# Waits added ahead of GpSimd's scatters and gathers in a graph network kernel

**Trace summary.** The page is one execution under the profiler, slowest core; times in us unless marked ns, Lnnn a source line. Parts: engine busy times, 40 slices in busy tenths (PEclk is TensorE's granted clock), DMA queues, the critical chain, the costliest instruction groups (busy, mean ns, idle before and its releaser), DMA issues.

```text
span 5198.0 us, 141187 instructions
## 1 busy us (share of the span) xinstructions
PE 4303.1 (83%) x50439; PEld 4197.1 (81%) x50440; DVE 4023.0 (77%) x7714; ACT 2695.5 (52%) x6900; POOL 3268.4 (63%) x2584
## 2 busy tenths in 40 slices
PE   1146566565999999979999999899999989898898
PEld 1146566465999999979999997799999969898896
DVE  6178888535777777769888887888888888787787
ACT  1079999734777777764333434433333353333334
POOL 0178888877777772007677773677766647676672
PEclk7567777677999999989999999999999999999999
DMA  9954444585777775448888886788888858787784
GB/s 115 322 165 163 162 164 160 191 264 182 251 251 249 251 247 176 154 134 269 266 270 278 276 273 203 226 282 281 263 264 266 259 167 273 249 273 247 249 270 142
DMA packets 665206, 1188.18 MB, mean 229 GB/s; under 512 B 152026, under 2 KB 489772, under 8 KB 664764
## 3 DMA queue, kind: packets, MB, share of 16 engines
q1 hardware_dynamic: 440732, 833.33, 50.4%
q10 hardware_dynamic: 142848, 181.89, 11.7%
q0 software_dynamic: 81184, 166.43, 10.4%
HBM read 966.87 MB, written 214.44 MB: 227 GB/s over the span
## 4 chain that ended last, share of the span: by engine, by line
PE 67%; POOL 16%; issue 6%; SPq 4%; DVE 4%; DMA 2%; ACT 1%; DVEq 0%; POOLq 0%; PEld 0%; PEldq 0%
PE ps L1683 23%; PE ps L1669 16%; POOL attr_by_slot L658 15%; PE ps L1599 11%; PE ps L1586 9%; PE ps L1693 6%; SPq L497 1%; POOL unit_x L699 1%; PE ps L1736 1%; DMA h_rows<-att 1%; SPq L512 0%; DVE bn L1481 0%; PE ps L1738 0%; DMA gy<-in_edge_attr,gidx 0%; DVE unit_x L1351 0%
## 5 line engine op out<-in xcount | busy, mean ns | idle before, releaser
L699 POOL DMA_INDIRECT unit_x<-gin_rows,unit_src x1449 | 1804.9, 1246 | 738.4 <-issue 448.2
L658 POOL DMA_INDIRECT attr_by_slot<-abuf,ridx x1080 | 1404.7, 1301 | 518.1 <-issue 327.4
L1683 PE MATMUL ps<-dst_hot,sums 128*128 128x128 f32 x10584 | 1544.1, 287 | 13.2 <-ACT sums L901 8.8
L901 ACT ACTIVATE sums<-sums 128x512 f32<-128x512 f32 x1512 | 831.6, 572 | 1364.9 <-DVE sums L1374 1356.7
L1683 PEld LDWEIGHTS ps<-dst_hot,sums 128*128 128x128 f32 x10584 | 1335.1, 196 | 15.9 <-ACT sums L901 13.1
L1669 PE MATMUL ps<-x_parts,src_turned 128*128 128x128 bf16 x15876 | 1168.3, 223 | 160.1 <-issue 124.0
L1669 PEld LDWEIGHTS ps<-x_parts,src_turned 128*128 128x128 bf16 x15876 | 1044.2, 101 | 187.3 <-issue 170.6
L1374 DVE TENSOR_TENSOR sums<-ps,sums 128x512 f32<-128x512 f32 x1512 | 905.5, 616 | 329.3 <-PE ps L1669 311.0
L1366 DVE TENSOR_TENSOR dst_hot<-iota_one,dl_slot 128x896 f32<-128x896 f32 x756 | 819.4, 1084 | 0.0
L810 ACT ACTIVATE val<-ps,val 128x128 f32<-128x128 f32 x2597 | 720.0, 376 | 182.3 <-DVE val L1217 182.3
L1599 PE MATMUL ps<-val,src_hot 128*128 128x129 f32 x5194 | 697.1, 284 | 0.8 <-DVE sums L1157 0.3
(11 more groups left out here) (239 smaller groups left out, 4393.5 us busy)
## 6 DMA issues: line engine op xcount, KB each, us to landing
sums<-attr_by_slot SPq DMA_DIRECT2D x756, 448.0 KB
src_turned<-rows_by_group SPq DMA_DIRECT2D x756, 224.0 KB
turned_hot<-rows_by_block ACTq DMA_DIRECT2D x392, 384.0 KB
attr_by_slot<-zeros SPq DMA_DIRECT2D x36, 3136.0 KB, 16.5
unit_attr<-in_edge_attr SPq DMA_DIRECT2D x204, 448.0 KB
abuf<-in_edge_attr SPq DMA_DIRECT2D x72, 960.0 KB, 6.6
unit_x<-gin_rows,unit_src POOLq DMA_INDIRECT x1449
attr_by_slot<-abuf,ridx POOLq DMA_INDIRECT x1080
```

Of the source, the lines that this page charges most:

```text
L658: pool.indirect_dma_start(out=attr_table, out_offset=bass.IndirectOffsetOnAxis(ap=ridx[:, g, t0 + t:t0 + t + 1], axis=0), in_=abuf[:, k % ...
L699: pool.indirect_dma_start(out=unit_x[:, k % 2, t, :], out_offset=None, in_=gin_rows[n], in_offset=bass.IndirectOffsetOnAxis(ap=unit_src[:, ...
L901: act.activation(attr[:, first:first + tiles, :], attr[:, first:first + tiles, :], ACT.Relu).then_inc(s_msg, 1)
L1683: ins = pe.matmul(ps[:, 7, 0:WINDOW], attr[:, b, :], dst_hot[:, c % HOTS, b % G_TILES, :], start=(b == 0), stop=(b == BLOCKS - 1))
```

**Starting point.**

- time, median of 3 runs: 5196.2 us (5187.14 to 5198.23)
- profiled execution: 5199.7 us, span 5198.0 us
- PE, TensorE matmul: 4303.1 us busy (83%)
- DVE, VectorE: 4023.0 us (77%)
- ACT, ScalarE: 2695.5 us (52%)
- POOL, GpSimd: 3268.4 us (63%)
- L699, gathers of the units: 1449 times, 1246 ns each
- L658, scatters of the attributes: 1080 times, 1301 ns each

**Computes.**

```python
h = relu(layernorm(x))                                  # 6250 nodes x 128
x = x + gat(h, W, a, edge_weight, edges)                # one attention layer, 200000 edges
x_in = relu(layernorm(x))
for i in range(3):                                      # three layers
    msg = relu(x_in[src] + edge_attr)                   # 200000 x 128, edge_attr is 102 MB
    aggr = segment_sum(msg, dst)
    h = relu(bn((x_in + aggr) @ W1[i] + b1[i]))
    x_in = bn(h @ W2[i] + b2[i])                        # relu except in the last layer
return x + x_in
```

**Patch.** Ahead of half k of the first 34, GpSimd waits until `k * 3 // 2` groups are sorted and kept. In the other halves each single scatter waits for a chunk of the attention, three scatters to two chunks. In the layers gather t of a unit waits for one more summed half than gather t - 1.

```diff
+PACE = 3, 2
...
                 if k % 2 == 0 and g % FILL == 0:
                     pool.wait_ge(s_fill[g // FILL], 16 * min(FILL, BUCKETS - g))
+                if k < LOADS_THEN:
+
+                    pool.wait_ge(s_rowc, k * PACE[0] // PACE[1])
                 for t in range(n):
+                    if k >= LOADS_THEN:
+
+                        chunks = ((k - LOADS_THEN) * HALF_T + t) * PACE[1] // PACE[0]
+                        pool.wait_ge(s_added, A_CHUNKS * LEFT_AT + chunks + A_SLOTS)
                     pool.indirect_dma_start(
                         out=attr_table, out_offset=bass.IndirectOffsetOnAxis(ap=ridx[:, g, t0 + t:t0 + t + 1], axis=0),
                         in_=abuf[:, k % 2, t, :], in_offset=None).then_inc(s_scat[k % 2], 16)
...
                         u = unit(i, k)
                         pool.wait_ge(s_uraw, n * UNITS + u - 1 + 2)
                         for t in range(tiles_of(i, k)):
+
+                            pool.wait_ge(s_used, max(0, G_HALVES * BUCKETS * n + BY_UNIT * (R_UNITS * i + k - 2) + ADD_AT + t) + G_HALVES)
                             pool.indirect_dma_start(out=unit_x[:, k % 2, t, :], out_offset=None, in_=gin_rows[n],
                                                     in_offset=bass.IndirectOffsetOnAxis(ap=unit_src[:, u, t:t + 1], axis=0)).then_inc(s_ug[k % 2], 16)
```

**Effect.** New time over old: 1.0045, so close to no change.

The changed kernel takes 5217.54 us, as the median of 10 runs (5208.76 to 5224.8), against 5196.2 us before (11 runs beside it). The ratio is 1.0045, with a 95% interval of 1.0033 to 1.0056: 23 us slower, between 17 and 29. The profiled execution took 5210.81 us, with a span of 5209.1 us.

What follows compares the result with a forecast made beforehand. The sort was taken as bound by ScalarE with GpSimd's scatters beside it, the attention's later blocks and layers by TensorE. 5196 + 31 = 5227 us, shaded to 5224 us, range 5185 to 5245.

Steps and rivals of the forecast that it cites:

- The stall that takes every delay: Before the left-over gathers: nothing spare, other engines already wait 46 to 51 us; the delay lengthens this stall one for one.
- The size of the delay: Start of the sort: half 2 starts 53 us late, leaving 24 scatters more at 1.26 us each, about 31 us.
- run 30: Not a run's label but a duration: half 1 of the scatters, from about 312 us, was to take about 30 us.
- The other waits for groups: Later halves in the sort: a half takes 33 us against its pace of 21, so waits cost nothing, win nothing back.
- The attention: After the left-over gathers: TensorE full with or without scatters, which end near 2215 us, before the layers; no gain, no loss.
- The layers: Gathers of a unit spread over seven halves, the last still 9 us before its sum; about 0 expected.
- the strongest way to the other side: Round-end stops: spread gathers let reloads finish sooner, 2 us and some clock in 36 rounds, about 5165 us; faster: 0.17.

**Why the prediction was right, and what it left out.**

**The main cause.** The change makes the kernel 23 us slower (5217.54 against 5196.2 us, ratio 1.0045) because half 1 of the scatters, the second in order, waits for the first sorted group. GpSimd stands idle for 62.5 us ahead of it, at the start of the sort, while the half's data is there; and the pair of gathers of the left-over edges, which the attention needs at 1212 us, waits behind all 34 halves on the same engine. With only the waits ahead of halves 1 and 2 added, the kernel before took 5230.36 us, 32 us (25 to 38) over its 5198.7 us. With the waits for groups taken out of the change it took 5187.97 us, 9 us under. The wait ahead of half 2 is not seen to hold anything: in both traces that have it, half 2 starts 0.30 us after the last scatter of half 1. That the one wait ahead of half 1 does it alone is read from these traces; no run has it by itself.

**The stall that takes every delay, right.** The prediction said that nothing is spare ahead of the left-over gathers, since vector, scalar and tensor work already stood 46 to 51 us there. VectorE's stall grew from 45.9 to 70.1 us, and with two halves (30 scatters of 1.26 us, 38 us) moved behind the gathers the changed kernel went from 5217.54 to 5179.69 us, 38 us down.

**The size of the delay, right within 4 us.** The prediction had half 1 start at 312 us and run 30 us, so that half 2 would be 53 us late, and converted that to 24 missing scatters of 1.26 us, 31 us in all. Half 1 started at 312.75 us and ran 32.5 us, and half 2 came at 345.5 us in place of 290.5 us, 55 us late. 22 scatters were missing at 350 us and none more after that: 308 before and 309 after from 350 to 1017 us. The gathers came 27.2 us later. So one does not count the idle time itself, for two reasons. GpSimd had stood idle for 21.8 us after half 1 before the change too, waiting for row numbers from VectorE. And during the sort a scatter takes 2.2 us on the mean, and after it 1.26 us; the work missing from the slow stretch is made up in the fast one.

Why a scatter takes 2.2 us in the sort can be read from the two engines' timeline of the kernel before:

```profile
517.97 3.42 DVE L1106 TENSOR_TENSOR_SCAN scan<-keep_mask,blk_hot 128x1568 bf16<-128x1568 bf16 x1
518.06 4.10 POOL L658 DMA_INDIRECT attr_by_slot<-abuf,ridx  x1 [0.30 <-issue]
...
522.47 1.41 POOL L658 DMA_INDIRECT attr_by_slot<-abuf,ridx  x1 [0.30 <-issue]
```

This scatter begins 0.09 us after the start of VectorE's 3.42 us scan, takes 4.10 us and ends 0.77 us after the scan, where most scatters in the free stretch take 0.96 us. It is not alone. From 350 to 1017 us 93 of the 308 scatters take over 2.9 us, and each of them ends 0.76 to 0.85 us after one of VectorE's two long instructions: 46 after the scan, 47 after a 4.0 us bf16 TENSOR_TENSOR (L1083). Which scatters are held goes by the order of the starts: those that begin before such an instruction, or within 0.01 us of its start, keep their 0.96 us, and all that begin 0.03 us or more after its start are held to its end.

The Trainium skill ("SBUF — State Buffer", in the section "SBUF: two separate sides") says that VectorE and GpSimd share a pair of ports as an exclusive lock for a whole instruction, the second to start being fully blocked, when VectorE runs in a 2-port mode, or has two inputs in SBUF while the GpSimd operation reads SBUF. Both long instructions here have two inputs in SBUF, and a scatter's row numbers lie there too. The trace agrees in the form of the delay, blocked until the end of the other instruction. The same section says that a `tensor_tensor` was not seen to stall DMAs; here 47 scatters are stretched to 3.6 to 4.8 us beside one, and the measurement decides. No run here took the two instructions away to show that they are the cause.

**The other waits for groups, right.** A half takes 33 us against 21 us of its pace, so from half 3 on the groups are always ahead. From 350 to 1017 us the kernel issues 308 scatters with no such wait, 308 with the two ahead of halves 1 and 2, and 309 with all of them.

**The attention, right.** TensorE was said to be full with or without scatters. Between the left-over gathers and the end of the attention lie 1088.9 us before and 1089.4 us after, though the scatters now run until 2233 us in place of ending by 2000 us. With the layers' waits alone the kernel took 5189.12 us, and with those and the attention's waits 5187.97 us, 1 us apart.

**The layers, wrong in size.** They were put at zero. The waits there alone made the kernel before 11 us faster (5 to 16). With the 32 us of the two waits at the head that makes 21 us slower, against 23 us measured for the whole change. The forecast of 5224 us is 6 us over the measured 5217.54 us chiefly because this term was missing; its 31 us for the delay lie within the 25 to 38 us that the two waits cost by themselves. That it came so near has some luck in it: the sum was 5227 us and was lowered by 3 us without a stated reason, and the delay of 27.2 us at the gathers and the 32 us (25 to 38) at the end differ by 5 us that no run explains, though the interval covers it.

The mechanism named as the strongest way to the other side, shorter stops of TensorE at the ends of the rounds, was put at 2 us in each of 36 rounds. The stops shrank by 6 us in the sum of all rounds (122.7 to 116.4 us on the mean of two traces without and four with these waits). Where the other 5 us come from stays open; the traces differ from one another by as much. The row that the prediction read for such a stop, 4680 to 4690 us, is one of layer 3, and it does not show every engine idle: GpSimd is busy for 3.47 of the 10 us. Nor are the stops alike: in the kernel before they sum to 32.4 us in layer 2 and to 62.2 us in layer 3.

**What to carry to other kernels.**

A wait that is meant to spread transfers evenly must be checked at its first steps, not at its mean rate: here a pace of 21 us per half is harmless to an engine that needs 33 us, and its first step costs 62.5 us of idle time (41 us more than before), because the thing it counts starts late. Before an engine's queue is paced, look for what stands behind it in program order on the same engine; the pair of gathers stood behind 510 scatters, and each scatter that was late made it later by 1.26 us. Convert lost time into missing operations, and price these at the rate of the stretch in which they are made up.

**What was not expected of the hardware.**

The seven gathers of a unit, spread over seven summed halves in place of one burst, made the layers 11 us faster (ratio 0.9979, 0.9969 to 0.9989), although TensorE has no idle time ahead of the products that use them, with or without these waits, and a gather got longer on the mean (1246 to 1283 ns). Of this, 6 us are seen in the idle time of TensorE that the trace calls "issue"; what makes it shorter is not shown.

A scatter's time in the sort is decided by which engine starts first: 0.96 us when GpSimd begins before VectorE's long two-input instruction or within 0.01 us of its start, and up to 4.8 us when it begins later, while that instruction runs.
